# A mixing stage run as one unrolled pipeline over all batches, with a ring of rows and slots

**Profile.** The page is one execution under the profiler, slowest core; times in us unless marked ns, Lnnn a source line. Parts: engine busy times, 40 slices in busy tenths (PEclk is TensorE's granted clock), DMA queues, the critical chain, the costliest instruction groups (busy, mean ns, idle before and its releaser), DMA issues. The chain is left out here.

```text
span 5773.8 us, 71505 instructions
## 1 busy us (share of the span) xinstructions
PE 5208.6 (90%) x18152; PEld 3158.9 (55%) x18152; DVE 4367.2 (76%) x5317; ACT 3695.3 (64%) x5001; POOL 2060.5 (36%) x1388
## 2 busy tenths in 40 slices
PE   2888888977889988897679999999999999999999
PEld 1333333323555555554246666666666666666677
DVE  8555555347889888884998888888888888888833
ACT  1333333356667666663678878788887877878754
POOL 0000000047677666660013333333333333333354
PEclk9999999998999999998889999999999999999999
DMA  9999999732333333323999999999999999999986
GB/s 367 382 379 381 374 380 383 295 134 78 97 94 104 102 95 95 95 84 133 327 346 402 403 397 402 389 401 397 388 389 393 398 397 391 396 391 395 398 299 227
DMA packets 829437, 1729.46 MB, mean 300 GB/s; under 512 B 50048, under 2 KB 587008, under 8 KB 718464
## 3 DMA queue, kind: packets, MB, share of 16 engines
q1 hardware_dynamic: 755328, 1389.81, 66.0%
q10 hardware_dynamic: 73728, 335.58, 14.1%
HBM read 1050.95 MB, written 674.23 MB: 299 GB/s over the span
## 5 line engine op out<-in xcount | busy, mean ns | idle before, releaser
L1041 POOL TENSOR_TENSOR y_lo<-y_centred_tile,y_hi 128x1024 fp32r<-128x1024 f32 x512 | 1039.9, 2052 | 1721.5 <-ACT y_centred_tile L1377 1405.7
L1256 PE MATMUL blur_psum<-y_hi,band_hi 128*128 128x512 f32 x4096 | 1128.8, 417 | 8.8 <-DVE y_tile L1134 7.4
L1239 PE MATMUL conv_psum<-u_in,w_conv 128*128 128x512 f32 x2048 | 966.6, 615 | 107.3 <-DVE pair_sums L1112 84.8
L1256 PE MATMUL blur_psum<-y_lo,band_hi 128*128 128x512 f32 x4096 | 1042.7, 397 | 7.2 <-POOL y_lo L1041 6.8
L1256 PEld LDWEIGHTS blur_psum<-y_hi,band_hi 128*128 128x128 f32 x4096 | 765.7, 188 | 279.0 <-issue 100.8
L1112 DVE TENSOR_TENSOR pair_sums<-gelu_out,conv_psum 128x512 f32<-128x512 f32 x1024 | 653.5, 684 | 302.7 <-ACT conv_psum L1347 292.9
L1256 PEld LDWEIGHTS blur_psum<-y_lo,band_hi 128*128 128x128 f32 x4096 | 769.7, 188 | 200.6 <-POOL y_lo L1041 16.2
L1134 DVE SCALAR_TENSOR_TENSOR y_tile<-blur_psum,rstd_all,y_tile 128x1024 f32<-128x1024 f32 x512 | 639.6, 1277 | 159.3 <-PE blur_psum L1256 152.0
L1347 ACT ACTIVATE gelu_out<-conv_psum,bn_shift,bn_scale 128x512 f32<-128x512 f32 x512 | 397.2, 776 | 525.8 <-PE conv_psum L1239 503.4
L1239 PEld LDWEIGHTS conv_psum<-u_in,w_conv 128*128 128x128 f32 x2048 | 397.6, 197 | 553.6 <-issue 395.9
L558 POOL TENSOR_TENSOR tap_products<-tap_products 128x512 f32<-128x512 f32 x512 | 652.2, 1274 | 128.9 <-ACT tap_products L786 108.8
(11 more groups left out here) (165 smaller groups left out, 5434.1 us busy)
## 6 DMA issues: line engine op xcount, KB each, us to landing
x_tile<-x SPq DMA_DIRECT2D x256, 1024.0 KB, 10.1
y_scratch<-x_tile ACTq DMA_DIRECT2D x256, 1024.0 KB, 8.5
y_tile<-y_scratch SPq DMA_DIRECT2D x512, 512.0 KB, 10.9
out<-y_tile SPq DMA_DIRECT2D x512, 512.0 KB, 10.0
x_stream<-x SPq DMA_DIRECT2D x192, 1024.0 KB, 11.4
x_resident<-x SPq DMA_DIRECT2D x160, 1024.0 KB, 11.1
z_scratch<-z_tile ACTq DMA_DIRECT2D x256, 256.0 KB, 7.1
z_in<-z_scratch SPq DMA_DIRECT2D x256, 256.0 KB, 3.5
```

What stands on the lines that cost most here:

```text
L1041: nc.gpsimd.tensor_tensor(y_lo[:, h, part, 2:2 + W], y_c[:, part, :], y_hi[:, h, part, 2:2 + W].bitcast(F32), ALU.subtract).then_inc(s_lo, 1)
L1239: nc.tensor.matmul(cv[s][:], w[:, s * C:(s + 1) * C], u_t[:, k % US, :], start=True, stop=True).then_inc(s_mm, 1)
L1256: ins = nc.tensor.matmul(bl[t][:, 2 * c:2 * c + 2, :], wt[:, kw, :], y[:, h, ch:ch + 2, kw:kw + W], start=(m == 0 and kw == 0), stop=(m == ...
```

**Timings so far.**

| what | before |
|---|---|
| time, median of 3 runs | 5783.29 us (5782.67 to 5785.78) |
| time of the profiled execution | 5775.72 us |
| its span | 5773.8 us |
| busy in the span: TensorE, VectorE | 5208.6 us (90%), 4367.2 us (76%) |
| busy in the span: ScalarE, GpSimd | 3695.3 us (64%), 2060.5 us (36%) |

**Computes.**

```python
h = jnp.concatenate(haar_dwt(_gn(x)), axis=1)
h = gelu(batchnorm(conv1x1(h, w_c1, b_c1), bn1_g, bn1_b))   # z, then h
res = h
o = dwconv3x3(h, dw_w, dw_b)               # 3x3, one filter per channel
o = layernorm_chw(o, gn_g, gn_b)           # mean and variance over one whole batch item
o = conv1x1(o, pw1_w, pw1_b)
o = gelu(o)
o = conv1x1(o, pw2_w, pw2_b)
h = o + res                                # u
h = gelu(batchnorm(conv1x1(h, w_c2, b_c2), bn2_g, bn2_b))
x = x + haar_idwt(...h...)
x = x + blur4x4(_gn(x))                    # layer 1
```

**Modification.** The loop over batches becomes a straight sequence of positions p, written out for all 256 steps: at position p step p enters, and step p - 39 (`LEAVE`) leaves, whatever batch either belongs to. The plane becomes a ring of 41 blocks of four rows, one block of zero rows between batches; the outputs of the taps lie in 36 slots. The normalization of a batch is cut into five pieces on VectorE, put at positions 4, 5 and 6 after the batch's last entering position, among the other work; the two averages are one matmul of two columns. The folded weights and the bias get two buffers. The product with `pw1` has one PSUM bank where it had two, since the normalization's columns get a bank of their own; its matmul now stands behind that of `pw2` in a position. The edge rows of the ring, the gap rows and two copies of wrapped rows are extra small instructions. The constants are loaded in two parts, and five small tables of the tail are allocated after the stage.

```diff
...
+ALL2 = B * STEPS
 PE_TAPS = 2
 ACT_TAPS = 3
 DVE_TAPS = TAPS - PE_TAPS - ACT_TAPS
...
+BEHIND = 7
+LEAVE = STEPS + BEHIND
+BLOCKS = STEPS + 1 + BEHIND + 1
+O_SLOTS = STEPS + BEHIND - 3
...
-        plane = sb("h_plane", [128, H2 + 2, W2 + 2])
-        o_buf = sb("depthwise_out", [128, STEPS, BANK])
+        plane = sb("h_ring", [128, 4 * BLOCKS + 2, W2 + 2])
+        o_buf = sb("depthwise_out", [128, O_SLOTS, BANK])
...
-        w1f = sb("pw1_folded", [128, C])
+        w1f = sb("pw1_folded", [128, 2, C])
...
-        p1_p = [ps(f"pw1_psum{i}", [128, BANK]) for i in range(2)]
+        p1_p = ps("pw1_psum", [128, BANK])
...
-        small = g_p[:, 256:260]
+        small = ps("small2", [128, 4])
...
+        def block_of(e):
+            return e // STEPS * (STEPS + 1) + e % STEPS
+        def tap(k, e):
             kh, kw = k // 3, k % 3
...
+            r = block_of(e) % BLOCKS * R2 + kh
+            return plane[:, r:r + R2, kw:kw + W2]
+        def rows_of(e):
+            r = 1 + block_of(e) % BLOCKS * R2
+            return plane[:, r:r + R2, 1:1 + W2]
+        def freed_by(at):
+            if at < BLOCKS:
+                return None
+            b, j = divmod(at - BLOCKS, STEPS + 1)
+            return b * STEPS + min(j, STEPS - 1)
+        def wait_rows(engine, e):
+            if e % STEPS == STEPS - 1:
+                engine.wait_ge(s_h, e + 1)
+                engine.wait_ge(s_fill, e // STEPS + 1)
+            else:
+                engine.wait_ge(s_h, e + 2)
...
+            def load(e):
+                if e >= 4:
+                    sp.wait_ge(s_h, e - 3)
+                b, j = divmod(e, STEPS)
+                sp.dma_start(z_in[:, e % 4, :], zv[b, :, j * BANK:(j + 1) * BANK]).then_inc(s_z[e % 4], 16)
+            def store(l):
+                sp.wait_ge(s_u, l + 1)
+                b, j = divmod(l, STEPS)
+                sp.dma_start(uv[b, :, j * BANK:(j + 1) * BANK], u_t[:, l % 4, :]).then_inc(s_ust[l % 4], 16)
+            for p in range(-AHEAD, ALL2 + LEAVE):
+                if p + AHEAD < ALL2:
+                    load(p + AHEAD)
+                if p == 0:
+                    sp.dma_start(w1[:], pw1).then_inc(s_w, 16)
+                    sp.dma_start(w2[:], pw2).then_inc(s_w, 16)
+                    sp.dma_start(K[:, C:], const[:, C:]).then_inc(s_w, 16)
+                if p >= LEAVE:
+                    store(p - LEAVE)
...
+            def gap(b):
+                at = b * (STEPS + 1) + STEPS
+                last = freed_by(at)
+                if last is not None:
+                    pool.wait_ge(s_u, last + 1)
+                r = 1 + at % BLOCKS * R2
+                if at % BLOCKS == 0:
+                    pool.memset(plane[:, 4 * BLOCKS + 1, :], 0.0)
+                pool.memset(plane[:, r:r + R2, :], 0.0).then_inc(s_fill, 1)
...
+            for e in range(ALL2 + 1):
+                b, j = divmod(e, STEPS)
+                if j == STEPS - 4:
+                    gap(b)
+                if j == 1 and b >= 1 or e == ALL2:
+                    pool.wait_ge(s_pow, b + 1)
+                    nc.gpsimd.tensor_tensor(t[:, 3:4], t[:, 2:3], neg_half[:, 0:1], ALU.pow).then_inc(s_rs, 1)
...
+            def residual(l):
+                dve.wait_ge(s_p2, l + 1)
+                if l >= 4:
+                    dve.wait_ge(s_ust[l % 4], 16 * (l // 4))
+                    dve.wait_ge(s_tr, l - 3)
+                nc.vector.scalar_tensor_tensor(
+                    u_t[:, l % 4, :].rearrange("p (r c) -> p r c", c=W2),
+                    p2_p[:].rearrange("p (r c) -> p r c", c=W2), V[:, V_PW2B:V_PW2B + 1],
+                    rows_of(l), ALU.add, ALU.add).then_inc(s_u, 1)
+            def depthwise(e):
+                dve.wait_ge(s_dw, e + 1)
+                if e >= O_SLOTS:
+                    dve.wait_ge(s_p1, e - O_SLOTS + 1)
...
+            def norm_columns(b):
                 dve.wait_ge(s_o, (b + 1) * STEPS)
                 nc.vector.memset(waiter[:], 0.0)
                 ln.link(nc.vector.bn_aggr(mv[:], bst[:].rearrange("p a b -> p (a b)")))
...
+                ln.link(nc.vector.tensor_tensor(t[:, 0:1], mv[:, 0:1], V[:, V_DWB:V_DWB + 1], ALU.add))
+                nc.vector.scalar_tensor_tensor(t[:, 1:2], t[:, 0:1], t[:, 0:1], mv[:, 1:2],
                                                ALU.mult, ALU.add).then_inc(s_lnm, 1)
...
+            def norm_variance(b):
+                dve.wait_ge(s_lna, b + 1)
+                ln.link(nc.vector.tensor_copy(t[:, 4:5], small[:, 0:1]))
+                ln.link(nc.vector.scalar_tensor_tensor(t[:, 5:6], t[:, 4:5], t[:, 4:5], small[:, 1:2],
+                                                       ALU.mult, ALU.subtract))
+                nc.vector.tensor_scalar(t[:, 2:3], t[:, 5:6], -1.0, EPS, ALU.mult, ALU.add).then_inc(s_pow, 1)
+                ln.link(nc.vector.tensor_tensor(t[:, 8:9], V[:, V_DWB:V_DWB + 1], t[:, 4:5], ALU.subtract))
+            def norm_fold(b):
                 dve.wait_ge(s_rs, b + 2)
                 ln.link(nc.vector.tensor_tensor(t[:, 6:7], t[:, 3:4], V[:, V_GNG:V_GNG + 1], ALU.mult))
...
+                ln.link(nc.vector.tensor_scalar(w1f[:, b % 2, :], w1[:], t[:, 6:7], None, ALU.mult))
+                nc.vector.scalar_tensor_tensor(t[:, 7:8], t[:, 8:9], t[:, 6:7], V[:, V_GNB:V_GNB + 1],
                                                ALU.mult, ALU.add).then_inc(s_ln, 1)
+            def norm_bias(b):
                 dve.wait_ge(s_lnb, b + 1)
...
+                nc.vector.tensor_tensor(b1[:, b % 2:b % 2 + 1], small[:, 2:3], V[:, V_PW1B:V_PW1B + 1],
+                                        ALU.add).then_inc(s_b1, 1)
...
+            def add_gram(b):
+                dve.wait_ge(s_gm, (b + 1) * STEPS)
+                nc.vector.tensor_tensor(gram[:], gram[:], g_p[:, 0:C + 1], ALU.add).then_inc(s_gacc, 1)
+                dve.wait_ge(s_gacc, b + 1)
+            dve.wait_ge(s_w, 48)
+            for p in range(LAG_TAPS, ALL2 + LEAVE + LAG_GRAM + 1):
+                l = p - LEAVE
+                b, j = divmod(p, STEPS)
+                if l >= STEPS and (l - LAG_GRAM - 1) % STEPS == STEPS - 1:
+                    add_gram((l - LAG_GRAM - 1) // STEPS)
+                if 0 <= l < ALL2:
+                    residual(l)
+                if j == LAG_STATS and 1 <= b <= B:
+                    norm_variance(b - 1)
+                if j == LAG_STATS + 1 and 1 <= b <= B:
+                    norm_bias(b - 1)
+                if p - LAG_TAPS < ALL2:
+                    depthwise(p - LAG_TAPS)
+                if j == LAG_STATS and 1 <= b <= B:
+                    norm_fold(b - 1)
+                if 0 <= p - LAG_STATS < ALL2:
+                    statistics(p - LAG_STATS)
+                if j == LAG_STATS - 1 and 1 <= b <= B:
+                    norm_columns(b - 1)
...
+            def pw2_step(l):
+                pe.wait_ge(s_g1, l + 1)
+                if l >= 1:
+                    pe.wait_ge(s_u, l)
+                nc.tensor.matmul(p2_p[:], w2[:], v_t[:, l % 2, :], start=True, stop=True).then_inc(s_p2, 1)
+            def pw1_step(l):
+                if l >= 1:
+                    pe.wait_ge(s_g1, l)
+                if l % STEPS == 0:
+                    pe.wait_ge(s_ln, l // STEPS + 1)
+                nc.tensor.matmul(p1_p[:], w1f[:, l // STEPS % 2, :], o_buf[:, l % O_SLOTS, :],
+                                 start=True, stop=True).then_inc(s_p1, 1)
...
+            for p in range(LAG_DW, ALL2 + LEAVE + LAG_GRAM):
+                l = p - LEAVE
+                b, j = divmod(p, STEPS)
+                if p == LAG_DW + 1:
+                    pe.wait_ge(s_w, 48)
+                if 0 <= l < ALL2:
+                    pw2_step(l)
+                if 0 <= l + 1 < ALL2:
+                    pw1_step(l + 1)
+                if j == LAG_STATS and 1 <= b <= B:
+                    pe.wait_ge(s_lnm, b)
+                    nc.tensor.matmul(small[:, 0:2], n128[:], t[:, 0:2], start=True, stop=True).then_inc(s_lna, 1)
+                if j == LAG_STATS + 1 and 1 <= b <= B:
+                    pe.wait_ge(s_ln, b)
                     nc.tensor.matmul(small[:, 2:3], w1[:], t[:, 7:8], start=True, stop=True).then_inc(s_lnb, 1)
...
+                if p - LAG_DW < ALL2:
+                    taps_step(p - LAG_DW)
+                if 0 <= l - LAG_TR < ALL2:
+                    transpose_step(l - LAG_TR)
+                if 0 <= l - LAG_GRAM:
+                    gram_step(l - LAG_GRAM)
...
+            def gelu_first(e):
+                act.wait_ge(s_z[e % 4], 16 * (e // 4 + 1))
+                at = block_of(e)
+                last = freed_by(at)
+                if last is not None:
+                    act.wait_ge(s_u, last + 1)
+                rows = z_in[:, e % 4, :].rearrange("p (r c) -> p r c", c=W2)
+                if at % BLOCKS == BLOCKS - 1:
+                    nc.scalar.activation(plane[:, 0, 1:1 + W2], rows[:, R2 - 1, :], ACT.Gelu,
```

(190 more changed lines are left out.)

74 lines of the change are left out of this document (4 added, 70 removed).

**Estimate beforehand.** TensorE and VectorE together were taken to bound the joint steps, with idle time lost at each batch's end. Savings of 154 + 12 less costs of 40 + 6 gave 120 us less: 5663 us, range 5625 to 5705.

**Outcome.** Run time went down by 1.6%.

| what | before | after |
|---|---|---|
| time, median | 5782.98 us (5776.14 to 5785.78, 4 runs, one more than above) | 5686.36 us (5681.06 to 5694.48, 4 runs) |
| after divided by before | | 0.9835 (95% interval 0.9820 to 0.9849) |
| span of the profiled execution | 5773.8 us | 5685.9 us |
| TensorE, VectorE busy | 5208.6, 4367.2 us | 5206.1, 4380.2 us |
| ScalarE, GpSimd busy | 3695.3, 2060.5 us | 3721.4, 2068.4 us |

The kernel became 96.6 us faster. The engines do the same work, by their busy times to within 1%; what went is idle time. First the windows view of the kernel after: a stretch with entering work only, a joint one and one with leaving work only, which answer to the earlier trace rows.

The account below looks back on a forecast made before the run.

Parts of the forecast that it names:

- The drain and refill at a batch's end: Mixing stage, between batches: 172 us apart against 32 steps of 4.7 us; seven loop passes give back 7 x 22 = 154 us.
- What stays of the normalization: At each batch's end, normalization work remains on a VectorE with little slack: 5 us per batch, 40 us given back.
- Three more lone steps at each end: At the mixing stage's two ends, three more steps run alone, entering 3.9 us and leaving 2.9 us: 6 us lost.
- The first pass: First loop pass: saves at least the chain from the gram addition to the next residual, some 12 us.
- The way to a slower kernel: In 221 joint steps TensorE waits for ScalarE, 0.7 us each: 155 us, time about 5818 us; slower had chance 0.04.
- What bounds a joint step: Where both halves overlap, TensorE (no idle time) and VectorE (busy 36.62 of 40 us) limit together, 4.7 us per step.

Follow-up runs that it names:

- run 40: Words of "run 40 steps behind": leaving work 40 steps behind instead of 39, ring of 42 blocks, against the change; 5677.36 us, ratio 0.9802 to the kernel before.
- the second trace of the change: The change, unchanged, run and traced again beside the unchanged kernel before: 5688.70 us against 5788.08 us, ratio 0.9830.

**Why the prediction was right.**

The main cause of the gain is that the batches now run into each other. In the kernel before, the entering half ran out at the end of each batch, the normalization stood alone, and the pipeline filled again, so batches followed each other at 172.2 us on average. With the change they follow at 155.8 to 159.9 us (147.2 for the last, which already runs partly alone). Over the seven distances that is 1205.7 us down to 1091.4 us, 114.3 us less, out of a mixing stage that became 107.3 us shorter. That the order did it and not the missing loops is shown by writing the loops out alone: 5786.13 us, ratio 0.9996.

The prediction was 120 us less (5663 us); measured were 96.6 us less (5686.36 us), inside its range. Point by point:

- **The drain and refill at a batch's end, 22 us each.** The mechanism was right, the size was off: this is the mis-sized term of the sum. It was put at 22 us in each of seven passes, 154 us. The prediction read the joint step as 4.7 us, by dividing 51 VectorE instructions in 40 us by six, and 32 steps as 150 us. Without the normalization of the later batches, batches of the new order come 152.5 us apart, 4.77 us per step, which is also the median distance of two residuals. The loss at a boundary was 172.2 - 152.5 = 19.7 us, over seven passes 138 us and not 154. A count of whole instructions in one window was too coarse for a number that is multiplied by 224.
- **What stays of the normalization, 5 us per batch, 40 us in all.** Right. Leaving it out for seven batches made the stage 32.4 us shorter, 4.6 us per batch, 37 us for eight. Most batches came 156.7 us apart with it and 152.5 us without; in these 4.2 us TensorE waited 0.48 us for the columns of the averages and 2.72 us for the folded weights. At two batch ends TensorE's clock fell as well, which cost another 4.9 us of the 32.4.
- **Three more lone steps at each end, 6 us.** About right: 4.0 us entering and 3.05 us leaving by the traces give 3 x (4.0 + 3.05 - 4.77) = 7 us.
- **The first pass, 12 us.** Not measured by itself. With the other terms as measured, and this one as predicted, the sum is 138 + 12 - 37 - 7 = 106 us, and the stage became 107.3 us shorter.
- **Not in the prediction: TensorE's clock at a batch's end.** In the kernel before, the granted clock was 0.50 and 0.56 of full speed in 8 us at the ends of two batches, and the first three products of the next batch took 3.78 and 1.75 us, where one takes 1.02 us at full clock. By these rows some 2.5 us of the 19.7 us (an estimate: 3.78 + 1.75 - 3 x 1.02) were the clock and not the order itself. The clock fell while TensorE was busy for 1.17 of these 8 us, so the new order, which keeps it busy, removed this too at five of seven batch ends.
- **Not in the prediction: the tail.** Its code is untouched, and it took 3103.3 us in both traces of the change against 3094.2 and 3093.1 us, some 9 us more. With the 107 us of the stage that makes 98 us, beside 96.6 and 99.4 us between the medians of two comparisons. The loss builds up through the tail: counted from the last gram addition, the sum that ends a unit of layer 0 comes 1 to 4 us later than before at the 128th of 256 units and 8 to 10 us later at the last, while the DMA engines are full (busy share 1.05 over 600 us). Why is open.
- **The way to a slower kernel, one PSUM bank for the first product.** It was named with up to 0.7 us in each joint step. In the kernel before, one bank and the swapped order left the joint step at 4.77 us and still cost 37 us, about 5 us at each start of a batch, where the pipeline is empty and TensorE's clock then stayed low (0.55 over 9 us, where it was 1.00). The change starts from empty once, so it does not pay this at every batch.
- **What bounds a joint step.** The prediction named TensorE and VectorE together. TensorE is the one: it has no idle time at full clock in either kernel, while VectorE waits for it before most residuals, 0.26 us each under the change.

**What to carry to other kernels.**

Where a pipelined stage ends each item with a reduction whose result is needed before that item's second half can start, letting the next item's first half run on and the second half lag by a few steps hides nearly all of the drain; it costs ring buffers, a few lone steps at the ends and the reduction's own work. Take the size of such a gain from the distance of two like events, less a step's time measured as the distance of two like instructions, not from a count in a window. When the stage is full, the small serial work that is left (here 4.6 us per batch) is what to look at next; letting the leaving work run 40 steps behind in place of 39 cut TensorE's longest wait from 2.72 to 1.78 us, but the clock then fell at more batch ends, and in the trace the batches came no closer.

**What the runs showed of the hardware.**

The fold's two small VectorE instructions are slow when GpSimd is busy. In the timeline of the kernel after, with the last batch and GpSimd idle, they took 0.29 and 0.22 us:

```profile
2479.28 0.29 DVE L683 TENSOR_SCALAR pw_folded<-pw_weights,small_columns 128x128 f32<-128x128 f32 x1
2479.60 0.22 DVE L684 SCALAR_TENSOR_TENSOR small_columns<-small_columns,vectors 128x1 f32<-128x1 f32 x1
```

In the middle of the stage they took 1.26 and 1.12 us, and each ended within 0.1 us of the GpSimd addition that was running when it started (the line at 1541.27 holds two of them, of some 1.3 us each); TensorE then waited 2.72 us for them. The first line is its shorter wait, for the columns of the averages:

```profile
1535.57 0.38 PE L780 MATMUL small<-small_columns,mean_over_channels 128*128 128x2 f32 x2 [0.48 <-DVE small_columns L667]
...
1540.05 1.26 POOL L605 TENSOR_TENSOR depthwise_out<-depthwise_out,tap_products 128x512 f32<-128x512 f32 x1
1540.13 1.26 DVE L683 TENSOR_SCALAR pw_folded<-pw_weights,small_columns 128x128 f32<-128x128 f32 x1
1541.27 2.68 POOL L601 TENSOR_TENSOR tap_products<-tap_products 128x512 f32<-128x512 f32 x2
...
1541.43 1.12 DVE L684 SCALAR_TENSOR_TENSOR small_columns<-small_columns,vectors 128x1 f32<-128x1 f32 x1
...
1542.69 1.10 PE L746 MATMUL pw_psum<-depthwise_out,pw_folded 128*128 128x512 f32 x2 [2.72 <-DVE small_columns L684]
```

That is 1.9 us more of VectorE's time per batch, in which TensorE waits, for two instructions that took 0.29 and 0.22 us in the kernel before, where GpSimd was idle. The Trainium skill, in "SBUF — State Buffer", section "SBUF: two separate sides", says that VectorE and GpSimd share one pair of ports as an exclusive lock for a whole instruction, and that a VectorE instruction with two SBUF inputs or in a two-port mode takes part in it. The trace agrees: the taps and the residual, which take one input from PSUM, keep their 0.75 us beside the same additions.

At two of the seven boundaries TensorE's clock fell at the end of the same wait. In the windows view of the kernel after, the granted clock fell to 0.81 and 0.63 of full speed on average over 6 us and was back at 1.00 in the next window:

```profile
1852.00:1858.00 6.00, 3.27 (x11) 1.44 (x9) 5.05 (x7) 2.54 (x4) 5.02 (x4) 0.81 0.08 24
1858.00:1864.00 6.00, 6.00 (x21) 3.59 (x20) 3.79 (x6) 1.68 (x3) 2.27 (x2) 0.63 0.27 87
1864.00:1870.00 6.00, 6.00 (x25) 3.32 (x24) 5.09 (x8) 4.22 (x8) 3.05 (x4) 1.00 0.27 87
```

A pair of instructions of the first product took 2.04 us there, at 1856.08, against 1.10 us at 1542.69, which is the step from 2.4 to 1.2 GHz; at the other boundary the pair at 2015.94 took 1.91 us:

```profile
2015.94 1.91 PE L746 MATMUL pw_psum<-depthwise_out,pw_folded 128*128 128x512 f32 x2 [2.73 <-DVE small_columns L684]
```

These two batches came 159.9 and 158.4 us apart, most others 156.7, so by the distances the low clock cost 3.2 and 1.7 us. The same two boundaries show it in the second trace of the change (159.8 and 158.4 us). A shorter wait did not spare the clock: with leaving work 40 steps behind in place of 39, TensorE's wait was 1.78 us, and the clock fell at five of seven boundaries.
